# Group statistics of a long-convolution kernel summed over partitions as three 16-bit pieces

**Trace summary.** The page is one execution under the profiler, slowest core; times in us unless marked ns, Lnnn a source line. Parts: engine busy times, 40 slices in busy tenths (PEclk is TensorE's granted clock), DMA queues, the critical chain, the costliest instruction groups (busy, mean ns, idle before and its releaser), DMA issues.

```text
span 737.9 us, 17566 instructions
## 1 busy us (share of the span) xinstructions
PE 707.6 (96%) x6794; PEld 623.8 (85%) x6794; DVE 598.5 (81%) x1043; ACT 531.3 (72%) x669; POOL 633.7 (86%) x778
## 2 busy tenths in 40 slices
PE   1689999999999999999999999999999999999998
PEld 1578888888888888888888888888888888888887
DVE  8895999789977798778987799777997877875545
ACT  7888779676777778766886667777777667676651
POOL 1489999999989998999989999899989987877770
PEclk9999999999999999999999999999999999999999
DMA  8474786976787876878778767778768788655343
GB/s 306 180 211 143 222 280 214 315 235 232 245 267 248 274 226 212 278 247 250 246 241 264 245 217 248 267 248 280 216 207 277 250 267 249 227 159 167 126 134 148
DMA packets 135762, 170.93 MB, mean 232 GB/s; under 512 B 3200, under 2 KB 69760, under 8 KB 135680
## 3 DMA queue, kind: packets, MB, share of 16 engines
q1 hardware_dynamic: 135680, 169.82, 71.0%
HBM read 101.39 MB, written 67.63 MB: 229 GB/s over the span
## 4 chain that ended last, share of the span: by engine, by line
PE 87%; POOL 5%; DVE 3%; ACT 2%; issue 2%; DMA 0%; POOLq 0%; ACTq 0%
PE y_ps L770 43%; PE z_ps L751 42%; POOL t_sb L466 2%; POOL xl L456 2%; PE gen_ps L803 1%; POOL ang L413 1%; ACT u_sb L544 1%; ACT u_sb L619 0%; PE st_ps L731 0%; POOL g_a L413 0%; PE z_ps L770 0%; ACT xh L626 0%; DMA a_in<-in_params 0%; ACT u_sb L549 0%; POOL osc L413 0%
## 5 line engine op out<-in xcount | busy, mean ns | idle before, releaser
L751 PE MATMUL z_ps<-W,xh 128*128 128x256 f16 x2048 | 344.3, 273 | 1.3 <-POOL xl L456 1.3
L770 PE MATMUL y_ps<-W,zh 128*128 128x256 f16 x2032 | 342.9, 273 | 1.7 <-DVE t_sb L927 0.8
L456 POOL TENSOR_TENSOR xl<-u_sb,xh 128x1024 f16<-128x1024 f32 x128 | 273.9, 2140 | 36.0 <-ACT xh L626 35.8
L751 PE MATMUL z_ps<-W,xl 128*128 128x256 f16 x1024 | 278.5, 272 | 0.0
L770 PE MATMUL y_ps<-W,zl 128*128 128x256 f16 x1016 | 275.3, 271 | 0.0
L905 DVE SCALAR_TENSOR_TENSOR zl<-z_ps,zh 128x512 f16<-128x512 f32 x256 | 164.6, 684 | 127.4 <-ACT zh L634 127.2
L634 ACT ACTIVATE zh<-z_ps 128x1024 f16<-128x1024 f32 x128 | 130.8, 1022 | 130.0 <-PE z_ps L751 127.8
L751 PEld LDWEIGHTS z_ps<-W,xh 128*128 128x128 f16 x2048 | 198.8, 98 | 27.2 <-POOL xl L456 1.6
L770 PEld LDWEIGHTS y_ps<-W,zh 128*128 128x128 f16 x2032 | 194.8, 96 | 29.5 <-issue 1.4
L466 POOL TENSOR_SCALAR t_sb<-x_sb,t_coef 128x512 f32<-128x512 f32 x256 | 204.5, 808 | 0.0
L927 DVE SCALAR_TENSOR_TENSOR t_sb<-y_ps,y_bc,t_sb 128x512 f32<-128x512 f32 x254 | 177.9, 741 | 0.7 <-PE y_ps L770 0.7
(11 more groups left out here) (142 smaller groups left out, 351.7 us busy)
## 6 DMA issues: line engine op xcount, KB each, us to landing
x_sb<-in_x SPq DMA_DIRECT2D x64, 1024.0 KB, 6.5
out<-t_sb SPq DMA_DIRECT2D x63, 1024.0 KB, 5.4
W<-v_rows SPq DMA_DIRECT2D x31, 1032.0 KB, 8.2
W<-v_rows SPq DMA_DIRECT2D x8, 129.0 KB, 3.8
g_b<-osc SPq DMA_DIRECT2D x12, 64.0 KB, 4.2
v_rows<-v SPq DMA_DIRECT2D x32, 16.0 KB
out<-t_sb SPq DMA_DIRECT2D x1, 512.0 KB, 2.7
out<-t_sb SPq DMA_DIRECT2D x2, 256.0 KB, 2.3
```

What stands on the lines that cost most here:

```text
L456: pool.tensor_tensor(xl[:, n % 4], u_sb[:, n % 4], xh[:, n % 4], ALU.subtract).then_inc(xl_done, 1)
L751: ins = pe.matmul(z_ps[:, n % 2, i, L * t:L * t + L], u[:, n % 4, 2 * i + s, t, :], W[:, g % 2, row + half, s:s + L], start=n_mm == 0, sto ...
L770: ins = pe.matmul(second_out(n, i, s), z[:, n % 2, 2 * i + t, s, :], W[:, w, row + half, t:t + L], start=n_mm == 0, stop=n_mm == 5)
```

**Old kernel.**

| what | value |
|---|---|
| time, median of 3 runs | 740.22 us (740.09 to 740.24) |
| the profiled execution's own time | 739.92 us |
| its span in the profile | 737.9 us |
| granted TensorE clock | 1.00 |
| TensorE busy | 707.6 us (96%) |
| GpSimd busy | 633.7 us (86%) |
| VectorE busy | 598.5 us (81%) |
| ScalarE busy | 531.3 us (72%) |
| chain that ended last, TensorE's share | 87% |

**Computes.**

```python
def _gn(v, G=32, eps=1e-5):
    B_, C_, H_, W_ = v.shape
    g = v.reshape(B_, G, C_ // G, H_, W_)
    m = jnp.mean(g, axis=(2, 3, 4), keepdims=True)
    s = jnp.var(g, axis=(2, 3, 4), keepdims=True)
    return ((g - m) / jnp.sqrt(s + eps)).reshape(v.shape)
...
    y_f = jnp.einsum('bhmn,chmn->bchmn', u_f, k_f)
    y = jnp.fft.irfftn(y_f, s=(P1, P2), axes=(-2, -1))[..., :L1, :L2]
    y = y + jnp.einsum('bhxy,ch->bchxy', u, D)
...
    x = x + _L0_conv_ref(_gn(x), ...)
```

**Patch.** For groups 3 to 31 VectorE splits each of the four values of a partition (two means, two deviations) into three bf16 pieces, each the rounding of what the former left. One bf16 matmul with a bf16 matrix of 1/128 sums the 12 columns. ScalarE adds the three sums of each value with the accumulator of an activation, for the mean (`deviation`) and the variance (`variance`), one activation for each of the two images; a third of the epsilon goes in with each piece. The deviations move to even columns of `st`, and GpSimd sets two more constants at the start. Below, the declarations and the changes of column numbers are cut.

```diff
+        eps_third = sb("eps_third", [P, 1])
-        st = sb("st", [P, 2, 6])
+        st = sb("st", [P, 2, 8])
+        st16 = sb("st16", [P, 2, 3, 4], BF16)
+        st_rest = sb("st_rest", [P, 4])
+        ones16 = sb("ones16", [P, P], BF16)
+        pieces_junk = sb("pieces_junk", [P, 2, 2, 3])
...
             where = z_ps[:, s, i] if n == PAIRS - 1 else y_ps[:, i]
             return where[:, L * s:L * s + L]
+        def split_count(gg):
+            return 4 * (gg - 2)
+        def negm_count(gg):
+            return gg + 1 if gg < 3 else 2 * gg - 1
+        def ve_count(gg):
+            return gg + 1 if gg < 2 else 2 * gg if gg < G - 1 else 2 * gg - 1
+        def sums_of_pieces(gg):
+            return st_ps[:, 32 + 16 * (gg % 2):44 + 16 * (gg % 2)].rearrange("p (i c) -> p c i", i=3)
         def mean_count(gg):
...
             pool.memset(ident[:, :], 0.0).then_inc(s_const, 1)
             pool.memset(ones[:, :], 1.0 / P).then_inc(s_const, 1)
             pool.memset(eps_gn[:, :], GN_EPS).then_inc(s_const, 1)
+            pool.memset(eps_third[:, :], GN_EPS / 3.0).then_inc(s_ones16, 1)
             pool.memset(minus_half[:, :], -0.5).then_inc(s_const, 1)
+            pool.memset(ones16[:, :], 1.0 / P).then_inc(s_ones16, 1)
             pool.iota(steps[:, 0:LOW], pattern=[[1, LOW]], base=0, channel_multiplier=0,
                       allow_small_or_imprecise_dtypes=True).then_inc(s_const, 1)
             pool.iota(steps[:, LOW:LOW + HIGH], pattern=[[LOW, HIGH]], base=0, channel_multiplier=0,
...
                 def wide(col):
                     return col.unsqueeze(2).to_broadcast([P, 2, GC])
-                pool.wait_ge(ve_done, gg + 1)
+                pool.wait_ge(ve_done, ve_count(gg))
                 pool.tensor_tensor(r0[:, q, :], ve[:, q, :], minus_half[:, :], ALU.pow).then_inc(rec_done, 1)
                 pool.wait_ge(rec_done, gg + 1)
                 pool.tensor_tensor(nw[:, q, 0:2], r0[:, q, :], r0[:, q, :], ALU.mult).then_inc(nw_done, 1)
...
                 q = gg % 2
                 ps = 8 * ((gg + 1) % 2)
                 act.wait_ge(stat_ps, dev_count(gg))
+                if 2 <= gg < G - 1:
+                    act.wait_ge(ve_done, ve_count(gg - 1))
+                    for u in range(2):
+                        act.activation(pieces_junk[:, 1, u, :], sums_of_pieces(gg + 1)[:, 2 + u], ACT.Identity,
+                                       bias=eps_third[:, 0:1], accum_out=ve[:, q, u:u + 1]).then_inc(ve_done, 1)
+                    return
                 act.activation(ve[:, q, :], st_ps[:, ps + 4:ps + 6], ACT.Identity, bias=eps_gn[:, 0:1]
                                ).then_inc(ve_done, 1)
             def deviation(gg):
                 q = gg % 2
-                means = st_ps[:, 8 * q:8 * q + 4].rearrange("p (u s) -> p u s", s=2)[:, :, 0]
                 act.wait_ge(stat_ps, mean_count(gg))
-                act.activation(negm[:, q, :], means, ACT.Copy, scale=-1.0).then_inc(negm_done, 1)
-                act.wait_ge(negm_done, gg + 1)
+                if gg < 3:
+                    means = st_ps[:, 8 * q:8 * q + 4].rearrange("p (u s) -> p u s", s=2)[:, :, 0]
+                    act.activation(negm[:, q, :], means, ACT.Copy, scale=-1.0).then_inc(negm_done, 1)
+                else:
+                    act.wait_ge(negm_done, negm_count(gg - 1))
+                    for u in range(2):
+                        act.activation(pieces_junk[:, 0, u, :], sums_of_pieces(gg)[:, u], ACT.Copy, scale=-1.0,
+                                       accum_out=negm[:, q, u:u + 1]).then_inc(negm_done, 1)
+                act.wait_ge(negm_done, negm_count(gg))
                 for u in range(2):
                     act.activation(sq[:, q, u:u + 1], st[:, q, 2 * u:2 * u + 1], ACT.Square,
                                    bias=negm[:, q, u:u + 1]).then_inc(dev_done, 1)
                 act.wait_ge(dev_done, gg * 4 + 2)
                 for u in range(2):
-                    act.activation(st[:, 1 - q, 4 + u:5 + u], sq[:, q, u:u + 1], ACT.Identity,
+                    act.activation(st[:, 1 - q, 4 + 2 * u:5 + 2 * u], sq[:, q, u:u + 1], ACT.Identity,
                                    bias=st[:, q, 2 * u + 1:2 * u + 2]).then_inc(dev_done, 1)
             def split(n):
...
                 else:
                     pe.wait_ge(agg_done, (gg - 1) * 2)
                 if gg:
-                    pe.wait_ge(ve_done, gg)
+                    pe.wait_ge(ve_done, ve_count(gg - 1))
                 out, src = (t.rearrange("p (u s) -> p u s", s=2)[:, :, 0:1 if gg < 2 else 2]
                             for t in (st_ps[:, 8 * q:8 * q + 4], st[:, q, 0:4]))
...
             def dev_sum(gg):
                 q = (gg + 1) % 2
                 pe.wait_ge(dev_done, gg * 4 + 4)
-                pe.matmul(st_ps[:, 8 * q + 4:8 * q + 6], ones[:, :], st[:, q, 4:6], start=True, stop=True
+                pe.matmul(st_ps[:, 8 * q + 4:8 * q + 6], ones[:, :],
+                          st[:, q, 4:8].rearrange("p (u s) -> p u s", s=2)[:, :, 0], start=True, stop=True
                           ).then_inc(stat_ps, 1)
             def both_sums(gg):
-                q = gg % 2
-                pe.wait_ge(agg_done, (gg - 1) * 2)
+                pe.wait_ge(st_split, split_count(gg))
                 pe.wait_ge(dev_done, gg * 4)
-                pe.matmul(st_ps[:, 8 * q:8 * q + 6], ones[:, :], st[:, q, :], start=True, stop=True
-                          ).then_inc(stat_ps, 1)
+                pe.wait_ge(s_ones16, 2)
+                pe.matmul(st_ps[:, 32 + 16 * (gg % 2):44 + 16 * (gg % 2)], ones16[:, :],
+                          st16[:, gg % 2].rearrange("p i c -> p (i c)"), start=True, stop=True).then_inc(stat_ps, 1)
             def first_product(n):
                 if n >= PAIRS:
...
                     dve.wait_ge(bn_done, 2 * (n - 8) + 2)
                     dve.bn_aggr(st[:, q, 2 * u:2 * u + 2], bst[:, q, u].rearrange("p c s -> p (c s)")
                                 ).then_inc(agg_done, 1)
+                    if u and n // 4 > 2:
+                        in_pieces(n // 4)
+            def in_pieces(gg):
+                q = gg % 2
+                v = st[:, q, :].rearrange("p (c s) -> p c s", s=2)[:, :, 0]
+                dve.wait_ge(agg_done, 2 * gg - 2)
+                dve.wait_ge(dev_done, 4 * gg)
+                if gg > 4:
+                    dve.wait_ge(stat_ps, mean_count(gg - 2))
+                done = split_count(gg)
+                dve.tensor_copy(st16[:, q, 0], v).then_inc(st_split, 1)
+                dve.wait_ge(st_split, done - 3)
+                dve.tensor_tensor(st_rest[:, :], v, st16[:, q, 0], ALU.subtract).then_inc(st_split, 1)
+                dve.wait_ge(st_split, done - 2)
+                dve.tensor_copy(st16[:, q, 1], st_rest[:, :]).then_inc(st_split, 1)
+                dve.wait_ge(st_split, done - 1)
+                dve.tensor_tensor(st16[:, q, 2], st_rest[:, :], st16[:, q, 1], ALU.subtract).then_inc(st_split, 1)
             def z_lo(n):
                 if n >= PAIRS:
```

More of the change, by code:

```diff
@@ L163, in conv_block @@
         s_const = sem("constants_ready")
+        s_ones16 = sem("ones_of_16_bits_ready")
         s_dconst = sem("vector_constants_ready")
@@ L210, in conv_block @@
         agg_done = sem("agg_done")
+        st_split = sem("statistics_in_pieces")
         stat_ps = sem("partition_sums_in_psum")
@@ L560, in group_squares @@
                 act.wait_ge(s_as, 4 * gg + 4)
-                act.activation(st[:, 1 - gg, 4:6], sq[:, gg, :], ACT.Copy, scale=1.0 / (GC * 2 * L)).then_inc(dev_done, 4)
+                act.activation(st[:, 1 - gg, 4:8].rearrange("p (u s) -> p u s", s=2)[:, :, 0], sq[:, gg, :], ACT.Copy, scale=1.0 / (GC * 2 * L)).then_inc(dev_done, 4)
             act.wait_ge(s_par, 16)
```

**Forecast.** TensorE was taken to bound the kernel where the change acts. The cheaper sum takes off 1.7 us and 0.2 us is lost elsewhere: 740.2 - 1.7 + 0.2 = 738.7 us, range 737.4 to 741.2.

**Effect.** The kernel now needs 2.7% more time.

The changed kernel took 760.1 us in the median (759.81 to 761.18, 4 runs) against 740.15 us before: a ratio of 1.0272, 95% interval 1.0259 to 1.0284. It is 20.0 us slower, where 1.5 us less was forecast. The profiled execution took 759.81 us, with a span of 757.9 us.

A forecast was written before the change was run, and what follows sets the result against it.

The forecast's parts named there:

- The cheaper sum: TensorE's statistics sum, groups 3 to 31: one 16-bit pass halves its 0.12 us, so 29 x 0.06 = 1.7 us come off.
- ScalarE's reads: Variance and mean on ScalarE: some 1.4 us more in a group of 21.3 us, on an engine busy for 72%.
- The later start of GpSimd's inverse root: GpSimd begins some 0.6 us later, only where it waits for the variance, 9 times; 0.2 us counted lost in all.
- The step that failed: VectorE: four small operations of about 0.16 us, 0.7 us, ahead of an operation waiting about 1 us for ScalarE per pair.
- The way to the other side: GpSimd and ScalarE lose 0.6 us in nine groups, handing TensorE 5.4 us of waits: 743.9 us; slower by over 0.2%: 0.17.

**Why the prediction was wrong.**

The main cause of the 20 us: the four small VectorE operations that make the pieces are held until a GpSimd instruction ends. They took 64.2 us in all, 2.2 us a group, and VectorE has no time to spare where it also does table work. With the pieces left out the kernel took 737.1 us. With the same pieces taken through PSUM, the memory that TensorE writes its products to, it took 742.8; with the pieces as changed, between tiles in SBUF, the engines' working memory, 760.1. So the hold is worth 17.3 us, unheld pieces 5.7, and the rest of the change gains 2.9 against the 740.0 us of the kernel before. Some 2.5 of the 17.3, by my estimate, came by TensorE's clock: behind the first wait for pieces it fell once to the 1.2 GHz level, and a product took 5.19 us in place of 2.65; in the run by way of PSUM the granted clock was 1.00.

- **The cheaper sum** was expected to give back half of its 0.12 us, 1.7 us in all. The mechanism held, the size was too small: 0.01 us of it is left in the chain, and without the pieces the kernel was 2.9 us faster. The load of the 16-bit matrix costs next to nothing in the chain.
- **ScalarE's reads**, 1.4 us more a group, were expected to cost nothing. They took 1.7 us a group in place of about 0.4, 1.2 us more, and in the run without the pieces they did cost nothing that shows. The later start of GpSimd's inverse root was allowed 0.2 us; without the pieces GpSimd waited for the variance as before, 9 times and 7.4 us, and that run comes out within 0.3 us of the sum's gain alone.
- **The step that failed: "four small operations of about 0.16 us, 0.7 us, ahead of an operation that waits about 1 us for ScalarE in each pair."** Both halves failed. The 0.16 us came from a small operation in the first stretch of the program; in PSUM form the operations do take that, but between SBUF tensors, with GpSimd 83% busy, they took 2.2 us together. And the 1 us was a mean over 128 pairs. Before the change VectorE already ran from 256.2 to 288.8 us without an idle gap of over 0.2 us, as its timeline below shows, and time was lost in and right behind such stretches; in the last five groups, where it had gaps in nearly every pair, 1.3 to 2.3 us of pieces a group cost nothing.
- **The way to the other side** that was named, GpSimd and ScalarE handing waits on to TensorE for 743.9 us, was the wrong engine: in the run with the pieces alone, ScalarE as before, the loss was 18.8 us already.

VectorE in the kernel before, 256 to 290 us (start, us, engine, line, operation; an idle gap would stand in brackets at a line's end):

```profile
256.25 1.29 DVE L905 SCALAR_TENSOR_TENSOR zl<-z_ps,zh 128x512 f16<-128x512 f32 x2 [1.49 <-ACT zh L634]
...
260.26 2.57 DVE L934 TENSOR_SCALAR osc<-ang,phase 128x256 f32<-128x256 f32 x2
262.75 0.41 DVE L939 SCALAR_TENSOR_TENSOR osc<-osc,ang 128x256 f32<-128x256 f32 x1
263.08 1.27 DVE L905 SCALAR_TENSOR_TENSOR zl<-z_ps,zh 128x512 f16<-128x512 f32 x2
264.28 1.39 DVE L927 SCALAR_TENSOR_TENSOR t_sb<-y_ps,y_bc,t_sb 128x512 f32<-128x512 f32 x2
...
270.30 1.27 DVE L892 BATCH_NORM_STATS2 bst<-x_sb 128x6 f32<-128x512 f32 x2
271.60 0.27 DVE L895 BATCH_NORM_AGGREGATE st<-bst 128x2 f32<-128x24 f32 x1
271.78 2.47 DVE L939 SCALAR_TENSOR_TENSOR osc<-osc,ang 128x512 f32<-128x512 f32 x1
274.18 1.28 DVE L905 SCALAR_TENSOR_TENSOR zl<-z_ps,zh 128x512 f16<-128x512 f32 x2
...
289.37 1.29 DVE L905 SCALAR_TENSOR_TENSOR zl<-z_ps,zh 128x512 f16<-128x512 f32 x2 [0.53 <-ACT zh L634]
```

That kernel had the sign of the hold, too. Two of its groups on VectorE (shapes, count, busy us, mean ns, idle before):

```profile
L934 DVE TENSOR_SCALAR osc<-ang,phase 128x256 f32<-128x256 f32 x8 | 11.7, 1468 | 0.0
...
L934 DVE TENSOR_SCALAR osc<-ang,phase 128x512 f32<-128x512 f32 x16 | 11.3, 710 | 0.1
```

The same operation takes twice as long on half the columns. That isn't work, it is a hold, on one SBUF source and an SBUF target: in the changed kernel, where it met GpSimd at other moments, the form on 256 columns took 351 ns in the mean. A small operation between SBUF tiles must be priced by how long GpSimd's instructions last (its subtraction xl: 2.14 us).

The Trainium skill, page "SBUF — State Buffer", section "Who interferes with whom", has the rule: VectorE's second port pair is GpSimd's, and a copy or cast that runs in a two-port mode, or an operation with two SBUF inputs while GpSimd reads SBUF, waits for the whole GpSimd instruction where that one began first, while an operation with at most one SBUF input outside those modes doesn't contend. The trace agrees: of the 116 small casts and subtractions between SBUF tiles 75 took 0.30 us or more, and each of these ended at most 0.06 us behind a GpSimd instruction, while five operations with PSUM on one side took 0.16 to 0.17 us. Of the other 41, 29 began within 0.09 us of the start of a GpSimd instruction and were not held; whether they came first to the ports no run here shows.

Left open: the pieces alone, with the dearer sum and the short reads, took 758.8 us, 1.3 less than the whole change with its cheaper sum. That a gain on TensorE doesn't show in stretches that VectorE paces is an argument that no run tests; how the rest divides between ScalarE's reads and the chance of where operations meet was not tried.

**What to carry to other kernels.**

Price a small VectorE operation by its operands, not by its columns: between SBUF tensors, with GpSimd at work, it may last until a GpSimd instruction ends, and the profile shows that as busy time, with a mean far above the shortest of its group. Read an engine's slack in the stretch where the work is put, not from its idle time over the whole span. And a wait shows where a delay is met: taking the wait at the sum away moved it to another place and left the time at 760.3 us.

**What the runs showed of the hardware.**

Not expected: a cast of 128x4 values took 2.05 us while GpSimd's xl ran, and six casts were held over two GpSimd instructions in a row (one from 272.46 to 273.88 us). GpSimd itself did not slow: its xl took 2140 ns in the mean before and after. A copy from SBUF to PSUM (166 ns) was not held, nor a subtraction with one source in PSUM (161 to 170 ns). Behind a single wait of 3.5 us on TensorE, near 68 us, the granted clock was 0.50, the 1.2 GHz level, and the next product took 5.19 us in place of 2.65.
